# Router rows and logits of twelve tiles moved into the quantised stage, and five dense items moved ahead of the blocks

**Profile.** The page is one execution under the profiler, slowest core; times in us unless marked ns, Lnnn a source line. Parts: engine busy times, 40 slices in busy tenths (PEclk is TensorE's granted clock), DMA queues, the critical chain, the costliest instruction groups (busy, mean ns, idle before and its releaser), DMA issues.

```text
span 576.4 us, 13262 instructions
## 1 busy us (share of the span) xinstructions
PE 500.1 (87%) x3953; PEld 441.2 (77%) x3953; DVE 407.3 (71%) x1171; ACT 337.3 (59%) x771; POOL 381.6 (66%) x421
## 2 busy tenths in 40 slices
PE   3787999988688885776999991999999999999997
PEld 2456777766344554776999991999999999999996
DVE  5577777777999995646888771577767777777555
ACT  2377566545688995523555540376677766777532
POOL 4632859495697774826777776087777777777743
PEclk9789999989999998557999997799999999999998
DMA  9889960000000000332566732487777777777693
GB/s 318 349 277 329 326 211 3 2 1 1 2 1 2 2 0 0 137 104 82 186 214 236 245 114 104 130 146 139 142 145 142 138 140 144 143 142 106 68 321 134
DMA packets 53122, 78.18 MB, mean 136 GB/s; under 512 B 4928, under 2 KB 46016, under 8 KB 52672
## 3 DMA queue, kind: packets, MB, share of 16 engines
q1 hardware_dynamic: 36784, 54.26, 30.2%
q0 software_dynamic: 15984, 22.03, 20.0%
q10 hardware_dynamic: 288, 1.05, 0.5%
HBM read 35.26 MB, written 42.06 MB: 134 GB/s over the span
## 4 chain that ended last, share of the span: by engine, by line
PE 38%; POOL 12%; issue 7%; DVE 1%; DMA 1%; POOLq 0%; ACT 0%
POOL slots L1266 12%; PE psA L1405 6%; PE psA L1408 6%; PE psA L1406 6%; PE psT L1372 4%; PE psT L1370 3%; PE psY L1425 2%; PE psY L1426 2%; PE psY L1427 2%; PE psY L1429 2%; PE psY L1428 2%; PE psLog L1325 1%; PE psT L1315 1%; DVE w_experts L1715 1%; PE psTab L1425 0%
## 5 line engine op out<-in xcount | busy, mean ns | idle before, releaser
L1277 POOL DMA_INDIRECT sums<-x_tok,ids x87 | 134.1, 1542 | 54.8 <-ACT x_tok L1507 37.7
L1500 ACT ACTIVATE sg<-psA 128x176 f32<-128x176 f32 x151 | 48.0, 318 | 109.5 <-PE psA L1408 109.5
L1676 DVE TENSOR_TENSOR hp_lo<-psT,hp_hi 128x512 fp32r<-128x512 f32 (+1 forms) x151 | 86.7, 574 | 27.2 <-ACT hp_hi L1494 15.1
L1266 POOL DMA_INDIRECT slots<-h_rows,slot x72 | 73.6, 1022 | 35.3 <-issue 35.3
L1494 ACT ACTIVATE hp_hi<-psT 128x512 fp32r<-128x512 f32 (+1 forms) x151 | 76.7, 508 | 19.2 <-PE psT L1372 16.8
L1405 PE MATMUL psA<-w_experts,hp_lo 128*128 x238 | 77.9, 327 | 2.9 <-issue 2.9
L1408 PE MATMUL psA<-w_experts,hp_hi 128*128 x238 | 77.5, 326 | 0.0
L1406 PE MATMUL psA<-w_experts,hp_hi 128*128 x238 | 77.1, 324 | 0.0
L1372 PE MATMUL psT<-ident,act 128*128 128x128 f32 x302 | 58.2, 275 | 1.7 <-DVE act L1667 1.7
L1664 DVE SCALAR_TENSOR_TENSOR act<-psA,share,sg 128x128 f32<-128x128 f32 x87 | 30.5, 351 | 37.9 <-ACT sg L1500 37.6
L517 POOL TENSOR_SCALAR kbd<-k_sb,headmask 128x512 f32<-128x512 f32 x32 | 22.1, 710 | 39.0 <-ACT k_sb L661 38.9
(11 more groups left out here) (267 smaller groups left out, 1507.0 us busy)
## 6 DMA issues: line engine op xcount, KB each, us to landing
slots<-pad_row SPq DMA_DIRECT2D x1, 12528.0 KB, 41.0
x_tok<-slots SPq DMA_DIRECT2D x87, 144.0 KB, 2.6
w_stage<-in_expert_w_dram SPq DMA_DIRECT2D x16, 608.0 KB, 4.6
w_experts<-sums SPq DMA_DIRECT2D x9, 384.0 KB, 6.7
sums<-pad_row SPq DMA_DIRECT2D x2, 1664.0 KB, 13.3
wg_raw<-in_w_gate_dram SPq DMA_DIRECT2D x1, 2048.0 KB, 14.6
x_tok<-in_x_dram SPq DMA_DIRECT2D x1, 1536.0 KB, 10.2
sums<-x_tok SPq DMA_DIRECT2D x1, 1536.0 KB, 5.7
```

Of the source, the lines that this page charges most:

```text
L1266: pool.indirect_dma_start(out=k.slots, out_offset=bass.IndirectOffsetOnAxis(ap=slot[:, n, j:j + 1], axis=0), in_=hrow[:, n, :], in_offset= ...
L1277: pool.indirect_dma_start(out=k.sums[t % SUMS], out_offset=bass.IndirectOffsetOnAxis(ap=ids[:, t % IDS:t % IDS + 1], axis=0), in_=y[t % YB ...
L1500: nc.scalar.activation(sg[m % 2], psGU[m % 2][:, 0:FE], ACT.Silu).then_inc(s_sg, 1)
L1676: nc.vector.tensor_tensor(hp_lo[:, buf, first:, :], psT[buf][:, first:, :], hp_hi[:, buf, first:, :].bitcast(F32), ALU.subtract).then_inc( ...
```

**Old kernel.**

| what | value |
|---|---|
| time, median of 3 runs | 577.48 us (574.46 to 577.91) |
| profiled execution: its time, its span | 578.15 us, 576.4 us |
| TensorE busy, whole span | 500.1 us (87%) |
| VectorE, ScalarE, GpSimd busy | 407.3, 337.3, 381.6 us |
| chain that ended last: TensorE, GpSimd, issue | 38%, 12% (all scatters to slots), 7% |
| scatters to slots, one | 1022 ns, x72 |
| mean granted TensorE clock | 0.934 |

**Computes.**

```python
x = x + attn(layernorm(x), ctx)
x = x + bitlinear_mlp(layernorm(x))             # the quantised stage
h = layernorm(x)                                # "rows"
logits = h @ gate_w.T                           # 16 experts
scores = softmax(logits)
topk_w, topk_idx = top_k(scores, 6)
for e in range(16):
    out = (silu(h @ w_gate[e].T) * (h @ w_up[e].T)) @ w_down[e].T
    y = y + cw[:, e:e + 1] * out                # cw: topk_w at topk_idx, else 0
x = x + y
```

**Change tried.** Rows, statistics, transposes and logits of the sorted twelve tiles are made inside the quantised stage: rows on GpSimd instead of VectorE, with the first tiles' rows between its turns 8 and 15, transposes and logits on TensorE in its turns 14 to 17, copies out of PSUM on ScalarE. The largest logit is subtracted there too, and GpSimd makes its constants there. The expert stage starts with the exponential of the sorted logits; rows of the dense tiles are made by GpSimd there, and their logits come behind the ranks. The last dense tile's first five experts run ahead of the blocks, and eleven behind; the sums' loads no longer wait for weights to come free. GpSimd splits two experts instead of three, VectorE splits the third.

```diff
+        AGGREGATED = (6, 10, 13)
+        INVERSE = (7, 11, 14)
+        ROWS = {8: (0,), 9: (1,), 10: (2,), 11: (3,), 12: (4, 5), 13: (6, 7), 14: (8, 9), 15: (10, 11)}
...
@@ VectorE, turns of the quantised stage
+                    if n in AGGREGATED:
+                        aggregated(AGGREGATED.index(n))
-                dve.wait_ge(s_rows, NT)
-                for n in range(NT):
-                    nc.vector.bn_aggr(k.mv[:, n, :], k.xstats[:, n, :])
+                aggregated(3)
+                dve.wait_ge(s_blg, TS // 2)
+                nc.vector.tensor_reduce(largest, psLog, AX.X, ALU.max).then_inc(s_bmx, 1)
+                dve.wait_ge(s_bmx, 1)
+                nc.vector.tensor_tensor(k.logit[:, :, :], psLog, largest..., ALU.subtract)
@@ GpSimd, turns of the quantised stage
+                def routed_row(m):
+                    need(pool, s_brstd, m // 4 + 1)
+                    nc.gpsimd.tensor_scalar(k.hrow[:, m, 0:D], k.x[:, m, :], k.mv[:, m, 0:1], k.rstd[:, m:m + 1],
+                                            ALU.subtract, ALU.mult).then_inc(s_brow, 1)
...
+                    if n in INVERSE:
+                        inverse_deviations(INVERSE.index(n))
+                    for m in ROWS.get(n, ()):
+                        routed_row(m)
+                constants()
@@ ScalarE, turns of the quantised stage
+                    if 14 <= n < NT + 1:
+                        routed_out(2 * (n - 14))
+                        routed_out(2 * (n - 14) + 1)
+                nc.scalar.preload_act_table(ACT.Exp)
@@ TensorE, turns of the quantised stage
                     if n >= 2:
                         h_transposed(n - 2)
                     if n + 1 < NT:
                         up(n + 1, 1)
+                    if n == 14:
+                        routed_turned(0)
+                    if n > 14:
+                        routed_logits(2 * (n - 15))
+                        if n < NT + 1:
+                            routed_turned(2 * (n - 14))
                     if n >= 2:
                         down(n - 2)
+                    if n > 14:
+                        routed_logits(2 * (n - 15) + 1)
+                    if 14 <= n < NT + 1:
+                        routed_turned(2 * (n - 14) + 1)
@@ order of the expert stage
+LATE_FROM = 5
-ITEMS = ([(n, e) for e in range(E) for n in EARLY_DENSE] + [(None, t) for t in range(BLOCKS)]
-         + [(n, e) for e in range(E) for n in LATE_DENSE])
+ITEMS = ([(n, e) for e in range(E) for n in EARLY_DENSE] + [(n, e) for e in range(LATE_FROM) for n in LATE_DENSE]
+         + [(None, t) for t in range(BLOCKS)] + [(n, e) for e in range(LATE_FROM, E) for n in LATE_DENSE])
-ON_POOL = 3
+ON_POOL = 2
@@ loads of the sums
                 for c in range(CHUNKS):
-                    if c == 1:
-                        sp.wait_ge(s_G2, AFTER + FIN_EXPERTS)
@@ VectorE, start of the expert stage
-                for n in range(NT):
-                    row(n)
                 choice()
-                for i in range(TS // 2, NP):
+                for i in range(2):
                     dense_low(i)
+                weights_low(ON_POOL)
                 dense_choice()
```

More of the change, by code:

```diff
@@ L220, in attention_stage @@
         mx = b.sb("mx", [P, 2, HPC])
-        prob = b.sb("prob", [P, 4, HPC * S])
-        pT = b.sb("pT", [P, 2, 4, P])
+        flat_rows = k.hrow[:, :, :].rearrange("p n c -> p (n c)")
+        prob = flat_rows[:, 0:4 * HPC * S].rearrange("p (u f) -> p u f", u=4)
+        pT = flat_rows[:, 4 * HPC * S:4 * HPC * S + 8 * P].rearrange("p (u g q) -> p u g q", u=2, g=4)
         rinv = b.sb("rinv", [P, NH // 2, 2])
@@ L282, in attention_stage @@
                                       "hqTsb", "down", "x2", "rows"))
+        row_T = [h[:, :, :].rearrange("p t d -> p (t d)"), sub[:, 0, :, :].rearrange("p h s -> p (h s)")]
+        psTurn = [psRow[:, :], psUp[:, 512:1024]]
+        psLog = psUp[:, 0:TS * E].rearrange("p (n e) -> p n e", e=E)
+        (s_aggr, s_veps, s_brstd, s_brow, s_browT, s_browsb, s_blg, s_bmx, s_const) = (
+            b.sem("c_" + n) for n in ("aggr", "veps", "rstd", "row", "rowT", "rowsb", "lg", "mx", "const"))
         SCALES = [6 * (p + 1) for p, (first, end) in enumerate(INPUT_PARTS) for n in range(first, end)]
@@ L437, in statistics, with aggregated @@
                     nc.vector.bn_stats(k.xstats[:, n, :], k.x[:, n, :]).then_inc(s_rows, 1)
+                def aggregated(part):
+                    need(dve, s_rows, 4 * part + 4)
+                    for n in range(4 * part, 4 * part + 4):
+                        last = nc.vector.bn_aggr(k.mv[:, n, :], k.xstats[:, n, :])
+                    last.then_inc(s_aggr, 1)
                 for i in range(NP + 3):
@@ L499, in _ @@
                         statistics(n - 2)
-                dve.wait_ge(s_rows, NT)
-                for n in range(NT):
-                    nc.vector.bn_aggr(k.mv[:, n, :], k.xstats[:, n, :])
+                    if n in AGGREGATED:
+                        aggregated(AGGREGATED.index(n))
+                aggregated(3)
+                largest = mx[:, :, :].rearrange("p r h -> p (r h)")[:, 0:TS]
+                dve.wait_ge(s_blg, TS // 2)
+                nc.vector.tensor_reduce(largest, psLog, AX.X, ALU.max).then_inc(s_bmx, 1)
+                dve.wait_ge(s_bmx, 1)
+                nc.vector.tensor_tensor(k.logit[:, :, :], psLog, largest.unsqueeze(2).to_broadcast([P, TS, E]),
+                                        ALU.subtract)
             @block.gpsimd
@@ L612, in hidden_dequant, with inverse_deviations @@
                                             ALU.mult, ALU.mult).then_inc(s_dqh, 1)
+                def inverse_deviations(part):
+                    cols = slice(4 * part, 4 * part + 4)
+                    need(pool, s_aggr, part + 1)
+                    nc.gpsimd.tensor_scalar(k.veps[:, cols], k.mv[:, cols, 1], EPS, None, ALU.add).then_inc(s_veps, 1)
+                    need(pool, s_veps, part + 1)
+                    nc.gpsimd.tensor_tensor(k.rstd[:, cols], k.veps[:, cols], k.minus_half[:, cols], ALU.pow
+                                            ).then_inc(s_brstd, 1)
@@ new lines, in routed_row, with constants, in_turn @@
+                def routed_row(m):
+                    need(pool, s_brstd, m // 4 + 1)
+                    nc.gpsimd.tensor_scalar(k.hrow[:, m, 0:D], k.x[:, m, :], k.mv[:, m, 0:1], k.rstd[:, m:m + 1],
+                                            ALU.subtract, ALU.mult).then_inc(s_brow, 1)
+                def constants():
+                    step = [0]
+                    def in_turn(ins):
+                        ins.then_inc(s_const, 1)
+                        step[0] += 1
+                        pool.wait_ge(s_const, step[0])
+                    in_turn(nc.gpsimd.memset(k.ustrict[:, :], 1.0))
+                    nc.gpsimd.affine_select(out=k.ustrict[:, :], in_=k.ustrict[:, :], compare_op=ALU.is_ge, fill=0.0,
+                                            base=-1, pattern=[[1, P]], channel_multiplier=-1)
+                    in_turn(nc.gpsimd.memset(k.base16[:, :], float(P)))
+                    nc.gpsimd.affine_select(out=k.base16[:, :], in_=k.base16[:, :], compare_op=ALU.is_ge, fill=0.0,
+                                            base=-1, pattern=[[1, E]], channel_multiplier=-1)
+                    in_turn(nc.gpsimd.memset(k.incl16[:, :], 1.0))
+                    nc.gpsimd.affine_select(out=k.incl16[:, :], in_=k.incl16[:, :], compare_op=ALU.is_ge, fill=0.0,
+                                            base=0, pattern=[[1, E]], channel_multiplier=-1)
+                    nc.gpsimd.iota(k.iota_e[:, :], pattern=[[1, E]], base=0, channel_multiplier=0,
+                                   allow_small_or_imprecise_dtypes=True)
+                    nc.gpsimd.iota(k.iota_t[:, :], pattern=[[1, BLOCKS]], base=0, channel_multiplier=0,
+                                   allow_small_or_imprecise_dtypes=True)
+                    nc.gpsimd.iota(k.woff[:, BLOCKS:], pattern=[[WS, E]], base=0, channel_multiplier=0)
+                    nc.gpsimd.iota(k.hrow[:, :, ID_COL:ID_COL + 1].bitcast(I32), pattern=[[1, TS], [1, 1]], base=0,
+                                   channel_multiplier=TS)
+                    nc.gpsimd.memset(k.hrow[:, :, ID_COL + 1:], 0.0)
+                    nc.gpsimd.memset(k.ones_b[:, :], 1.0)
@@ L768, in hq_out, with routed_out @@
                                          ).then_inc(s_hqTsb, 1)
+                def routed_out(i):
+                    need(act, s_browT, i + 1)
+                    need(act, s_blg, i - 1)
+                    nc.scalar.activation(row_T[i % 2], psTurn[i % 2], ACT.Copy).then_inc(s_browsb, 1)
                 silu(0)
@@ L999, in _, with routed_turned, routed_logits @@
                         values(i - 1, 1)
+                def routed_turned(i):
+                    need(pe, s_brow, 2 * i + 2)
+                    if i == 0:
+                        pe.wait_ge(s_qTsb, NT)
```

(120 more changed lines are left out.)

21 lines of the change are left out of this document (4 added, 17 removed).

**Predicted.** Blocks were taken to wait for the 72 scatters, these for the choice, and the tail for the sums' loads following the blocks. 578 - 17 (earlier blocks) - 3 (tail) = 558 us, with 549 to 567 for 8 in 10.

**Outcome.** Change in run time: -0.96%.

| | before | with the change |
|---|---|---|
| time, median of 8 runs | 577.72 us (574.46 to 579.28) | 570.42 us (568.82 to 575.34) |
| ratio of the times, 95% interval | | 0.9904 (0.9875 to 0.9932) |
| profiled execution: time, span | 578.15, 576.4 us | 569.04, 567.3 us |
| TensorE busy, mean granted clock | 500.1 us, 0.934 | 495.1 us, 0.950 |
| GpSimd busy | 381.6 us | 398.9 us |

The kernel became faster by 1.0% by the ratio of the times (the two medians differ by 7.30 us, 1.3%), where 558 us, 3.4% less, was forecast.

A forecast was written before the change was run, and what follows sets the result against it.

The forecast's parts named there:

- 17 us off the start of the blocks: Ahead of the first block: scatters, and with them the blocks, start about 17 us earlier.
- the 2.5 that were charged: In the drain of the quantised stage: the moved work on TensorE, ScalarE and GpSimd lengthens the stage by 2.5 us.
- Rows, transposes and logits off the path: Between statistics and choice: of 20.98 us some 19.5 go; barrier, exponential and largest logit remain, estimated at 1.5 us.
- Dense items end about with the scatters: Ahead of the first block: with the scatters starting earlier, the 53 dense items end about when the scatters do.
- Three of 8.5 us kept in the tail: At the end: five late items gone save TensorE 8.5 us; sums' loads, last landing some 14 us after first issue, leave 3.
- The named way to the other side: In the drain: in-order queues hold each other, the stage grows by 20 us, the tail gives nothing: 578 us; no separate chance.

**Why the prediction was right in direction and wrong in size.**

The forecast was 558 us, by 17 us off the start of the blocks and 3 off the tail; 570.42 was measured, above the range of 549 to 567.

**Main cause: the quantised stage grew by 13.5 us, not by the 2.5 that were charged.** This is the step that failed. From the first to the last tile's residual add it took 71.65 us before and 85.11 after, and so took back most of the 16.6 us that were saved between there and the first scatter: counted from the first tile's residual add, the first block started 3.1 us earlier, not 17. The forecast read the drain, the last turns of the stage, as half idle from TensorE's 2.68 busy us of 5, saw that GpSimd had 4.21 of the same 5, and still charged 2.5 us for all of the moved work. Twelve rows alone took GpSimd 14.8 us, 1.23 each, and in the last turns two of them stand ahead of the gain multiply that the next tile's maximum on VectorE waits for: 9.3 us of waits that were not there before. TensorE had less to do behind them, and its granted clock fell to 0.50 (1.2 GHz) while it had moved transposes and logits still to do; eight logit passes took 1.73 us there against 0.96 at full clock.

That the length of GpSimd's rows makes most of this growth was shown by one kernel with the same work in the same places: with the rows as x plus a negated mean instead of x minus the mean they take 0.55 us, VectorE waits 2.0 us for the gain multiply instead of 9.3, TensorE keeps 1.00 in the drain, the stage falls by 8.9 of the 13.5 us to 76.26, and the kernel takes 563.16 us, a ratio of 0.9776 (0.9736 to 0.9816) to before. Cutting the rows to 8 of 256 columns brought the stage to 73.74 us. What makes the last 4.6 us with full rows stays open. Two other ways of relief did not help. Taking the transposes, copies and logits out of the drain left the stage at 82.76 us, so they are not the main cause. Moving the rows to VectorE left it at 84.03: the waits for the gain multiply were gone, but VectorE then stood 2.1 us for GpSimd's inverse deviations and 12.3 for the down projection, and TensorE's clock fell again; these were not taken apart.

The Trainium skill's "GPSIMD Engine Reference", section "Engine selection", calls GpSimd's elementwise add, multiply or maximum with one input roughly line-rate. These runs come near it for the add form alone: a row took GpSimd 0.55 us in the add form and 1.23 in the subtract form, against 0.40 on VectorE.

**Rows, transposes and logits off the path: right, but what follows them grew by 3.55 us.** Of the 20.98 us between the last statistics and the choice's work behind the exponential all but 1.5 were to go; 1.59 were left. The way from there to the first scatter was taken as unchanged, and was not: 9.42 us before, 12.97 after. With the last statistics 0.8 us shorter, 16.6 us went in all from the last residual add to the first scatter. The dense rows now stand on GpSimd ahead of its weight splits (4 x 1.22 us), and TensorE's ranks behind their transposes. With these rows on VectorE and the ranks first, the stretch from the last residual add fell from 15.92 to 13.58 us. Shortening the rows alone did not do it (15.62 us): operations of the choice that took VectorE 0.26 and 0.21 us before took 1.71 and 1.92 beside GpSimd's weight splits, and each ended within 0.12 us of a split. The Trainium skill's "SBUF — State Buffer", section "SBUF: two separate sides", says that VectorE, where its operation uses two ports or reads two inputs from SBUF, and GpSimd take a shared pair of ports in turn, each for its whole instruction. The two operations are in line with this; no run here took the splits away or shows how many ports they used.

**Dense items end about with the scatters: right.** TensorE waited 3.2 us ahead of the first block instead of 13.1. (The 0.82 busy us that the forecast read from 350 to 362 us were this block's own first work; ahead of it TensorE stood still.) But the scatters set that start, so filling the gap is worth only what the tail gives.

**Three of 8.5 us kept in the tail: wrong, none was.** From the first load of the sums to the end it took 27.70 us before and 27.63 after. That the loads move with the blocks was right; the last of them landed 16.2 us behind the first issue, not 14. The last chunk's add, three items ahead of the end, then kept VectorE waiting for 7.7 us and with it TensorE for 9.6. With the five items behind the blocks again the kernel took 569.9 us, the same. With the add behind the last item the tail fell by 5.0 us, and the kernel took 568.39, which the repeated runs do not set apart from 570.42.

**The named way to the other side** (queues of the drain holding each other, ScalarE's copies behind transposes that wait for GpSimd's rows, the stage longer by 20 us and the tail worth nothing) came nearest: 13.5 of the 20 and nothing in the tail. The link that mattered was another, the tile's own gain multiply behind the rows.

**The two profiles overstate the change.** The spans differ by 9.1 us, but 4.8 of these lie ahead of the quantised stage, where the instructions are the same and the granted clock differed (0.84 against 1.00 from 20 to 40 us). From there on the profiles differ by 4.3 us; the repeated times give 0.68 to 1.25% of 577.72, 3.9 to 7.2 us.

**What to carry to other kernels.**

Before work is moved into a stage's drain, price it on the engine that takes it, by a row of that engine with the same operation, and see what stands behind it in that engine's queue: idle time on the engine that has the most is no room on the others. Filling a gap ahead of a stage that something else starts only moves the wait; look for where the far end waits, here an add put ahead of items that did not need it. And compare two profiles from a mark behind which the code differs, not from the start.

**What the runs showed of the hardware.**

- On GpSimd the same row of 128x256 with two per-partition operands takes 1.23 us with subtract and multiply and 0.55 with add and multiply; with 8 columns instead of 256 the subtract form still takes 0.40.
- A stretch was shorter with more work on TensorE: with rows of 8 columns the stage took 73.74 us with the transposes and logits between the tiles' work, at a granted clock of 1.00 from 220 to 230 us, and 76.80 without them, at 0.73 and then 0.50 (one profile of each).
- The same code ahead of the quantised stage's first residual add took from 153.3 to 158.1 us in seven profiles, with granted clocks from 0.84 to 1.00 from 20 to 40 us.
